# A vision tower block on eight cores: scaling and casting the FFN weights on ScalarE, one clipping pass on VectorE, and new instruction orders

## The chip, the cores and the metric

One Trainium2 chip, 8 cores, the same program on each of them, with 16 of the 128 images each. The metric is the device time of one execution in microseconds, taken on the slowest core. Lower is better.

## What is computed

Each image of 3 x 224 x 224 is cut into 196 patches of 768 values. The reference computes, in float32:

```
h = patches @ W.T + b                                  # 196 tokens of 256
h = h + attn(layernorm(h))                             # local heads (8 x 16) on 128 columns, global heads on
                                                       # tokens compressed by 4, softmax gate between the two
h = h + ffn(layernorm(h))

def weight_quant(w):                                   # for w_gate, w_up (1024 x 256) and w_down (256 x 1024)
    scale = 1.0 / clip(mean(abs(w)), 1e-05)
    return clip(round(w * scale), -1.0, 1.0) / scale
def act_quant(x):
    scale = 127.0 / clip(max(abs(x), axis=-1), 1e-05)
    return clip(round(x * scale), -128.0, 127.0) / scale
def bitlinear(x, w): return act_quant(x) @ weight_quant(w).T
def ffn(x): return bitlinear(silu(bitlinear(x, w_gate)) * bitlinear(x, w_up), w_down)
```

Both attentions are causal. What matters here is weight_quant: each of the three weight matrices is turned once per core into -1, 0 or 1.

## The kernel before

Each core holds 3,136 tokens (16 images of 196), in 25 tiles of 128 rows (the last has 64). A tile passes these steps: its patches are loaded (load_x, 384 KB), split on ScalarE and VectorE or GpSimd into a high and a low part (x_high, x_low), multiplied on TensorE (embed_high, embed_low; the first three tiles by embed_direct), kept (keep_h), normalised and turned (normalise1, turn_ln1, keep_ln1t). Attention goes by 20 slots, 16 images and 4 groups of four for the global heads: project_qk, project_v, compress and project_global make queries, keys and values; high_part, rest_part and low_part split them into three bfloat16 parts; spread_part and spread_global write these to their places by DMA; score and negated_max find the row maxima, which turn_shifts, keep_shifts and place_shifts bring to the queries; scores_t and exp make the transposed weights, cut_future masks them, and weigh, turn_out, divide, turn_heads and project_out finish. Then the FFN by tiles: turn_z, up (gate and up projection), silu, product, scale_product, quantise, turn_prod (a DMA transpose), keep_prod_t, down, scale_down, add_residual, store.

Nothing loops at run time. Each engine's program is a long hand-written list of calls of such helpers (about 550 on TensorE, 460 on VectorE, 420 on ScalarE, 230 on GpSimd, and 156 on the DMA queue of SyncE), and each engine works through its list in order. A helper waits for semaphores, issues its instructions and counts up a semaphore of its own. In the list of TensorE stand further waits between the calls. So the order of a list decides what is late behind what. keep_warm (L607) is filler on TensorE: four matmuls of a constant into a free bank, 20 times in the list. Four of them stand at the start, the other 16 towards the end (from L1766 on).

The weights of the FFN come in late and are prepared between other work, for j = 0, 1, 2 (gate, up, down):

- load_weight(j), L338: one DMA of 1,024 KB into w_raw[j], which is room of prod for j = 0 and 2, of pr_room for j = 1. The third waits until the first has been clipped (raw_free).
- sum_weight(j), L2562 on VectorE: sum of magnitudes by partition; weight_total(j), L589 on TensorE: their sum over partitions; scale_weight(j): the mean and two reciprocals on VectorE.
- clip_weight(j, step), on VectorE alone: step 0 (L2522, a helper's line) multiplies by the scale and takes the minimum with 1, in place, in float32; step 1 (L2523) takes the maximum with -1 and writes int16, which rounds, into w_cl (room of p16); step 2 (L2588) casts int16 to bfloat16 into w_up or w_dn.

up(0) waits on TensorE for clipped to reach 4, quantise(0) on ScalarE for 6.

Of the kernel before, what the change touches and what calls it, by code (L numbers as in the profile page):

```python
# [9 lines left out]
ALU = mybir.AluOpType  # L10
ACT = mybir.ActivationFunctionType
# [121 lines left out]
def free(engine, semaphore, value):  # L133
# [7 lines left out]
    w_hi_ready w_lo_ready raw_free raw_sum tot_ps scaled clipped wo_ps wo_ready bo_ready ocb ones_set one_rows_set zeroed  # L141
# [11 lines left out]
def build(nc, a, out):  # L153
    ctx = ExitStack()
    with ctx:
# [154 lines left out]
        def _(sp):  # L310
# [124 lines left out]
            load_x(12)  # L435
# [7 lines left out]
            spread_global(0, 1, False)  # L443
            load_x(14)
            key_ones()
# [9 lines left out]
            load_x(17)  # L455
# [6 lines left out]
            place_shifts(4)  # L462
            spread_global(1, 1, True)
            spread_global(1, 0, True)
            spread_global(1, 0, False)
            load_x(18)
            spread_global(1, 1, False)
            spread_part(6, True)
            spread_part(6, False)
            load_x(20)  # L470
# [3 lines left out]
            load_x(19)  # L474
            place_shifts(6)
            spread_part(7, False)
            turn_prod(1)
            turn_prod(2)
            place_shifts(7)
            load_x(22)  # L480
            place_shifts(8)
            store(0)
            load_x(23)
            turn_prod(3)
            store(1)
            load_x(21)
            place_shifts(9)
            turn_prod(4)
            store(2)
            spread_part(8, True)  # L490
            load_x(24)
            turn_prod(5)
            store(4)
            spread_part(9, True)
            spread_part(9, False)
# [5 lines left out]
            store(3)  # L501
            turn_prod(7)
            spread_global(2, 0, False)
            spread_part(10, True)
            spread_part(11, False)
            turn_prod(8)
            store(5)
            spread_part(10, False)
            spread_part(11, True)
            turn_prod(9)  # L510
            place_shifts(10)
            store(6)
            turn_prod(10)
            place_shifts(11)
            store(9)
            store(7)
            place_shifts(12)
            place_shifts(13)
            turn_prod(11)
# [4 lines left out]
            place_shifts(14)  # L524
            spread_global(3, 0, True)
            spread_global(3, 1, True)
            spread_global(3, 0, False)
            spread_global(3, 1, False)
            spread_part(14, True)
# [5 lines left out]
            store(8)  # L535
            turn_prod(12)
            place_shifts(17)
            turn_prod(13)
            store(10)
            place_shifts(18)  # L540
# [3 lines left out]
            store(11)  # L544
            turn_prod(16)
            store(13)
            store(12)
            turn_prod(17)
            turn_prod(18)
            store(14)  # L550
            turn_prod(19)
            store(15)
# [3 lines left out]
            turn_prod(21)  # L556
            store(18)
            turn_prod(22)
            store(20)
            turn_prod(23)  # L560
            store(19)
# [11 lines left out]
        def _(pe):  # L573
# [257 lines left out]
            def up(t, half, b_gate, b_up):  # L831

                pe.wait_ge(S["zt_ready"], t + 1)
                if t == 0:
                    pe.wait_ge(S["clipped"], 4)
# [15 lines left out]
            keep_warm(0, 0)  # L851
            keep_warm(3, 1)
            keep_warm(1, 2)
            keep_warm(2, 3)
            embed_direct(0, 4)
            embed_direct(1, 5)
            embed_direct(2, 6)
            embed_high(3, 7)
            embed_low(3, 7)
            embed_high(4, 0)  # L860
            embed_low(4, 0)
            embed_high(5, 1)
            embed_high(6, 2)
            turn_ln1(0, 3)
# [2838 lines left out]
```

## Time and profile before

| | us |
|---|---|
| median of 3 runs | 339.39 (339.34 to 339.63) |
| the profiled execution, its own time | 337.37 |
| its span, slowest core (6) | 335.7 |
| spans of the eight cores | 328.0 to 335.7 |
| TensorE busy | 312.5 (93%), 3,150 matmuls |
| VectorE busy | 270.4 (81%) |
| ScalarE busy | 239.3 (71%) |
| GpSimd busy | 228.4 (68%) |
| DMA | 37.55 MB, mean 112 GB/s |

PE is TensorE, PEld its weight loads, DVE VectorE, ACT ScalarE, POOL GpSimd, and SPq the DMA queue of SyncE. The span runs on one core from the first instruction to the last; the execution's time also holds what lies around it. Lines are those of the kernel before; where a helper issues for many callers (L2519, L2522, L2523, L1895) the tile tells which it is. In a row of a timeline, what stands in brackets is the idle time of the engine just before the instruction, and what ended it; "issue" there means that no wait of the program accounts for it. PEclk is the clock granted to TensorE, as a share of full speed: 1.00 is 2.4 GHz, 0.50 is 1.2 GHz.

### The profile page before, as it was taken

What the parts mean: (1) busy time and instruction counts of PE and PEld (TensorE: products, weight loads), DVE (VectorE), ACT (ScalarE), POOL (GpSimd) and SP (SyncE); (2) the same over time, 40 slices, a digit from 0 to 9 for tenths busy, and PEclk for the clock granted to TensorE, in tenths of its full rate; (3) what the DMA queues carried; (4) which work ended last, traced back from release to release, by engine and by line L of the source; (5) the groups of instructions that cost most, each with busy time, mean ns of one, the idle gap of its engine ahead of it and who ended that gap; (6) DMA issues with size and microseconds to landing.
All of it is one profiled execution on the core that took longest, in us unless ns stands there. A gap on an engine that the chain in (4) does not pass through costs nothing. (4 is left out here: it accounts for less than half of the span.)

```text
span 335.7 us, 9279 instructions; the slowest of 8 cores (328.0 to 335.7 us)
## 1 busy us (share of the span) xinstructions
PE 312.5 (93%) x3150; PEld 236.3 (70%) x3150; DVE 270.4 (81%) x707; ACT 239.3 (71%) x492; POOL 228.4 (68%) x459
## 2 busy tenths in 40 slices
PE   7799988989998998999999999999998998899788
PEld 3698977768877676777786767788765875645344
DVE  0388697965698989897879999847999899989981
ACT  0447444265467897999889777684898889998862
POOL 6039999784887776678888676878837638458313
PEclk9999999995999999999999999999999999999999
DMA  6876996493444654146245485145336201324343
GB/s 175 211 216 187 318 201 138 94 231 110 88 81 114 133 118 75 38 112 98 63 122 96 116 149 97 53 88 78 68 76 126 51 2 34 78 67 90 86 110 87
DMA packets 57745, 37.55 MB, mean 112 GB/s; under 512 B 37106, under 2 KB 53858, under 8 KB 57314
## 3 DMA queue, kind: packets, MB, share of 16 engines
q1 hardware_dynamic: 57698, 36.95, 48.5%
q8 instruction: 26, 0.43, 0.6%
q14 instruction: 21, 0.17, 0.2%
HBM read 15.02 MB, written 3.21 MB: 54 GB/s over the span
## 5 line engine op out<-in xcount | busy, mean ns | idle before, releaser
L2649 DVE TENSOR_REDUCE nmax<-bank 68x2 f32<-68x392 f32 (+2 forms) x104 | 58.7, 589 | 3.9 <-PE bank L715 2.1
L2006 ACT ACTIVATE pt<-bank 128x392 f32<-128x392 f32 (+2 forms) x112 | 47.8, 471 | 18.9 <-PE bank L755 14.7
L840 PE MATMUL bank<-w_up,zt 128*128 128x512 bf16 (+1 forms) x200 | 49.7, 379 | 3.3 <-ACT zt L2061 2.4
L2072 ACT ACTIVATE sg<-bank,au 128x512 f32<-128x512 f32 (+1 forms) x50 | 33.5, 686 | 7.4 <-PE bank L840 4.5
L2519 DVE TENSOR_TENSOR prod<-bank,sg 128x512 f32<-128x512 f32 (+1 forms) x50 | 33.1, 679 | 2.9 <-ACT sg L2072 2.5
L617 PE MATMUL bank<-w_hi,x_hi 128*128 128x256 f32 (+1 forms) x132 | 34.4, 297 | 1.0 <-ACT x_hi L1918 1.0
L840 PEld LDWEIGHTS bank<-w_up,zt 128*128 128x128 bf16 (+1 forms) x200 | 17.5, 98 | 22.0 <-issue 5.0
L3382 POOL TENSOR_TENSOR x_lo<-xt,x_hi 128x768 fp32r<-128x768 f32 (+1 forms) x18 | 32.5, 1805 | 0.1
L3366 POOL TENSOR_SCALAR_AFFINE_SELECT pt<-pt 128x1024 f32<-128x1024 f32 (+1 forms) x32 | 28.7, 909 | 5.3 <-ACT pt L2006 5.1
L620 PE MATMUL bank<-w_lo,x_hi 128*128 128x256 f32 (+1 forms) x132 | 32.1, 281 | 0.0
L3408 POOL TENSOR_TENSOR res<-res,h 128x256 f32<-128x256 f32 (+1 forms) x25 | 18.3, 736 | 19.9 <-ACT res L2091 19.9
L2082 ACT ACTIVATE p<-prod,pq 128x1024 int16<-128x1024 f32 (+1 forms) x25 | 28.7, 1149 | 3.5 <-DVE pq L2785 3.3
L1918 ACT CAST x_hi<-xt 128x768 fp32r<-128x768 f32 (+1 forms) x22 | 17.9, 819 | 18.0 <-DMA xt<-in_x 16.4
L2780 DVE TENSOR_REDUCE pq<-prod 128x1 f32<-128x1024 f32 (+1 forms) x25 | 30.2, 1208 | 0.6
L848 PE MATMUL bank<-w_dn,ptt 128*128 128x256 bf16 (+1 forms) x200 | 26.0, 273 | 2.8 <-DVE ptt L2792 2.2
L617 PEld LDWEIGHTS bank<-w_hi,x_hi 128*128 128x128 f32 (+1 forms) x132 | 24.6, 186 | 2.0 <-issue 1.3
L3293 POOL TENSOR_TENSOR ve<-mv,eps 128x1 f32<-128x1 f32 (+2 forms) x34 | 6.9, 202 | 27.9 <-DVE mv L2612 22.9
L848 PEld LDWEIGHTS bank<-w_dn,ptt 128*128 128x128 bf16 (+1 forms) x200 | 18.7, 98 | 9.2 <-issue 3.4
L620 PEld LDWEIGHTS bank<-w_lo,x_hi 128*128 128x128 f32 (+1 forms) x132 | 24.6, 186 | 0.2
L3391 POOL TENSOR_TENSOR pr_room<-pr_room,gw 128x256 f32<-128x256 f32 (+1 forms) x25 | 16.9, 674 | 10.5 <-DVE gw L2519 10.5
L607 PE MATMUL bank<-still 128*128 128x512 bf16 x80 | 21.3, 407 | 1.5 <-DVE still L2527 1.0
L3296 POOL TENSOR_TENSOR rs<-ve,half_neg 128x1 f32<-128x1 f32 (+2 forms) x34 | 21.9, 643 | 0.0
(171 smaller groups left out, 882.7 us busy)
## 6 DMA issues: line engine op xcount, KB each, us to landing
xt<-in_x SPq DMA_DIRECT2D x23, 384.0 KB, 6.0
ks<-part SPq DMA_DIRECT2D x48, 98.0 KB, 3.6
qs<-part SPq DMA_DIRECT2D x48, 98.0 KB, 3.6
out<-res SPq DMA_DIRECT2D x24, 128.0 KB, 2.0
gqs<-gpart SPq DMA_DIRECT2D x24, 49.0 KB, 2.2
gks<-gpart SPq DMA_DIRECT2D x24, 49.0 KB, 2.6
prod<-in_ffn_gate SPq DMA_DIRECT2D x1, 1024.0 KB, 9.6
pr_room<-in_ffn_up SPq DMA_DIRECT2D x1, 1024.0 KB, 15.7
```

Of the source, the lines that this page charges most:

```text
L617: mm(o, x_hi[:, t % XB, k, 0:n], w_hi[:, k, :], start=(k == 0), stop=False)
L620: m = mm(o, x_hi[:, t % XB, k, 0:n], w_lo[:, k, :], start=False, stop=False)
L840: m = mm(bank[b][0:n, :], zt[:, t % 2, k, 0:n], w_up[:, k, c:c + HALF], start=(k == 0), stop=(k == 1))
L848: m = mm(bank[b][0:n, 0:E], ptt[:, t % 2, k, 0:n], w_dn[:, k, :], start=(k == 0), stop=(k == NK - 1))
L2006: act.activation(dst, src, ACT.Exp, scale=HD ** -0.5).then_inc(S["exp_ready"], 1)
L2072: act.activation(sg[0:n, half, :], bank[b][0:n, :], ACT.Silu, scale=au[0:n, s, 0, i:i + 1]).then_inc(S["sg_ready"], 1)
L2082: act.activation(p16[0:n, t % 2, :], prod[0:n, t % 2, :], ACT.Copy, scale=pq[0:n, t % 4, 3:4]).then_inc(S["p16_ready"], 1)
L2519: return dve.tensor_tensor(o, x0, x1, op)
L2649: dve.tensor_reduce(o, i, AX_X, ALU.max, negate=True).then_inc(S["s_read"], 1)
L2780: dve.tensor_reduce(pq[0:n, b, 0:1], prod[0:n, t % 2, :], AX_X, ALU.max, apply_absolute_value=True).then_inc(S["pmax_ready"], 1)
L3366: pool.affine_select(out=m, in_=m, compare_op=ALU.is_ge, fill=0.0, base=0, pattern=[[0, m.shape[1]], [1, m.shape[2]]], channel_multiplier= ...
L3382: pool.tensor_tensor(x_lo[:, t % XB, :, 0:n], xt[:, t % XT, :, 0:n], x_hi[:, t % XB, :, 0:n].bitcast(F32), ALU.subtract).then_inc(S["x_lo_ ...
```

## The change

It has two parts. The first moves two of the three passes over each FFN weight from VectorE to ScalarE. ScalarE multiplies the raw weight by its scale in place (scale_raw). VectorE takes minimum and maximum in one pass and writes int16 (clip_weight). ScalarE casts to bfloat16 (cast_weight). Two semaphores, raw_scaled and weight_cast, take the place of clipped.

```diff
+            def scale_raw(j):
+
+                act.wait_ge(S["scaled"], 3 * j + 3)
+                act.activation(w_raw[j], w_raw[j], ACT.Copy, scale=w_scale[:, j:j + 1]).then_inc(S["raw_scaled"], 1)
+
+            def cast_weight(j):
+
+                dst = (w_up[:, :, 0:INNER], w_up[:, :, INNER:], w_dn[:, :, :].rearrange("p c e -> p (c e)"))
+                act.wait_ge(S["raw_free"], j + 1)
+                cl = w_cl if j == 2 else w_cl.rearrange("p (k c) -> p k c", k=2)
+                act.copy(dst[j], cl).then_inc(S["weight_cast"], 1)
...
-            def clip_weight(j, step):
...
-                if step == 0:
-                    dve.wait_ge(S["scaled"], 3 * j + 3)
-                    ts(w_raw[j], w_raw[j], w_scale[:, j:j + 1], 1.0, ALU.mult, ALU.min).then_inc(S["clipped"], 1)
-                elif step == 1:
-                    dve.wait_ge(S["clipped"], 2 * j + 1)
-                    free(dve, S["clipped"], 2 * j)
-                    ts(w_cl, w_raw[j], -1.0, None, ALU.max).then_inc(S["raw_free"], 1)
-                else:
-                    dve.wait_ge(S["raw_free"], j + 1)
-                    cl = w_cl if j == 2 else w_cl.rearrange("p (k c) -> p k c", k=2)
-                    dve.tensor_copy(dst[j], cl).then_inc(S["clipped"], 1)
+            def clip_weight(j):
+
+                dve.wait_ge(S["raw_scaled"], j + 1)
+                free(dve, S["weight_cast"], j)
+                ts(w_cl, w_raw[j], 1.0, -1.0, ALU.min, ALU.max).then_inc(S["raw_free"], 1)
```

up(0) now waits for weight_cast 2 and quantise(0) for weight_cast 3.

The second part replaces the lists of all five engines, with the same calls otherwise: the same 3,150 matmuls, 233 copies and 25 transposes by DMA, and 20 keep_warm. The orders differ nearly everywhere, but only locally: a call moves by some places, and the FFN tiles stand at the same points beside the attention slots as before. The parts that the text speaks of, first the DMA queue (all its list up to the first spread_part):

```diff
             load_tok(0)
-            load_tok(2)
             load_first(0)
             load_tok(1)
+            load_first(2)
             load_first(1)
-            load_first(2)
+            load_tok(2)
+            load_bias_tok()
             load_x(1)
             load_x(2)
-            load_bias_tok()
             load_x(3)
             load_qkv()
             load_x(4)
             load_x(5)
+            load_x(7)
             load_x(6)
-            load_x(7)
+            load_x(8)
+            load_comp()
+            load_x(9)
+            load_proj()
+            load_x(10)
             load_weight(0)
-            load_x(8)
-            load_proj()
-            load_x(9)
-            load_comp()
-            load_x(10)
             load_x(11)
+            load_x(12)
             load_weight(1)
             spread_part(1, True)
-            load_x(12)
```

Later on it, load_x(15), load_x(17), load_x(16) in a row behind place_shifts(2) become load_x(15), load_x(16); load_x(17) comes behind place_shifts(4).

TensorE, without the waits between: weight_total(0) moves from ahead of the second project_qk to ahead of embed_high(12), weight_total(1) from ahead of embed_high(12) into the first scores, with a keep_warm behind it, and weight_total(2) from behind weigh(1) to behind weigh(2). Three keep_warm stand at the start instead of four, one stands behind weight_total(1), and 16 towards the end; behind the last down there is one instead of three. Around the first weighings:

```diff
-            weigh(0, 4)
-            scores_t(1, 2, 0)
-            turn_ln1(10, 5)
-            turn_out(0, 6)
-            scores_t(1, 3, 3)
-            turn_ln1(11, 2)
-            weigh(1, 4)
-            weight_total(2, 5)
+            scores_t(1, 2, 7)
+            turn_ln1(10, 3)
+            scores_t(1, 3, 0)
+            turn_shifts(2, 5)
+            weigh(0, 1)
+            weigh(1, 7)
+            turn_out(0, 5)
+            turn_ln1(11, 3)
```

ScalarE gets six calls more. Their surroundings:

```
high_part(3,5) scale_raw(0) keep_values(1,6) x_high(13) cast_weight(0) keep_ln1t(7,0) keep_ln1t(8,1) keep_ln1t(9,2)
scale_raw(1) high_part(4,1) x_high(14) exp(0,0,2)
...
keep_out(2,1) scale_raw(2) x_high(15)
...
high_global(1,3) cast_weight(1) keep_out(3,4)
...
silu(0,1,3) cast_weight(2) silu(1,0,3) keep_heads(4,5) quantise(0)
```

VectorE has three clip_weight instead of nine: clip_weight(0) stands behind sum_weight(1) and rest_part(2), clip_weight(1) between rest_part(4) and the last maximum of slot 2, clip_weight(2) in slot 5. sum_weight(0) stands behind keep_h(9) instead of behind moments1(5). fill_ones (two memsets) now comes ahead of fill_still, on which the first keep_warm waits.

## Rows read from the trace of the kernel before

**Rows 1.** Spans and mean granted clock of two cores, the slowest and the fastest

```profile
core 6: 335.7 us, clock 0.990
core 7: 328.0 us, clock 1.000
```

**Rows 2.** Core 6 by stretch: PE, PEld, DVE, ACT, POOL busy us (xinstructions), clock, DMA share, GB/s

```profile
30.00:60.00 30.00, 27.36 (x206) 24.45 (x205) 23.45 (x46) 13.45 (x35) 28.75 (x42) 1.00 0.84 206
60.00:90.00 30.00, 28.31 (x369) 23.23 (x368) 21.07 (x49) 14.53 (x35) 21.09 (x40) 0.89 0.59 135
...
120.00:300.00 180.00, 172.50 (x1944) 129.84 (x1943) 159.14 (x440) 152.53 (x312) 128.53 (x260) 1.00 0.39 80
300.00:336.00 36.00, 30.02 (x171) 15.46 (x168) 26.67 (x72) 24.02 (x40) 15.68 (x35) 1.00 0.41 94
```

**Rows 3.** Who waited for whom, 30 to 60 us: us in total, times, longest us

```profile
ACT x_hi L1918 <- DMA xt<-in_x: 9.0, 4, 4.9
...
PE bank L638 <- POOL ln L3316: 1.0, 1, 1.0
...
PE bank L617 <- ACT x_hi L1918: 0.9, 2, 0.5
PE bank L589 <- DVE w_sum L2562: 0.8, 1, 0.8
```

**Rows 4.** Timeline of GpSimd (POOL), core 6: start us, us, instruction

```profile
33.99 1.82 POOL L3341 TENSOR_TENSOR part<-rest,zero 128x392 bf16<-128x392 f32 x1
...
41.67 0.84 POOL L3341 TENSOR_TENSOR part<-rest,zero 128x392 bf16<-128x392 f32 x1
...
55.32 1.52 POOL L3316 TENSOR_SCALAR ln<-h,rs,nb 128x256 f32<-128x256 f32 x1
```

**Rows 5.** Timeline of VectorE (DVE), core 6, the same stretch

```profile
32.88 2.23 DVE L2522 TENSOR_SCALAR prod<-prod,w_scale 128x2048 f32<-128x2048 f32 x1
...
53.91 2.51 DVE L2523 TENSOR_SCALAR p<-pr_room 128x2048 int16<-128x2048 f32 x1
```

**Rows 6.** Timeline of TensorE, core 6, second weighing and first output projection

```profile
73.81 0.75 PE L776 MATMUL bank<-pt,vg 49*32 49x49 f32 x49
76.12 0.55 PE L776 MATMUL bank<-pt,vg 49*32 49x49 f32 x15 [1.57 <-issue]
...
91.21 0.41 PE L819 MATMUL bank<-w_o,aot 128*128 128x130 f32 x2
```

**Rows 7.** Timeline of TensorE, core 7, first and second weighing, first output projection

```profile
67.40 0.87 PE L784 MATMUL bank<-pt,va 128*32 128x196 f32 x16
...
71.02 1.19 PE L776 MATMUL bank<-pt,vg 49*32 49x49 f32 x64
...
84.36 0.49 PE L819 MATMUL bank<-w_o,aot 128*128 128x130 f32 x2
```

**Rows 8.** Core 6 by stretch, columns as in rows 2

```profile
78.00:80.00 2.00, 2.00 (x15) 1.66 (x14) 1.38 (x2) 0.89 (x2) 1.57 (x5) 0.50 0.08 25
```

**Rows 9.** Groups by shape: busy us, mean ns | idle us before

```profile
L2082 ACT ACTIVATE p<-prod,pq 128x1024 int16<-128x1024 f32 x24 | 27.6, 1148 | 1.8 <-DVE pq L2785 1.6
...
L2053 ACT ACTIVATE z<-pr_room,zq 128x256 int16<-128x256 f32 x24 | 12.0, 511 | 1.1 <-DVE zq L2749 1.1
...
L2522 DVE TENSOR_SCALAR prod<-prod,w_scale 128x2048 f32<-128x2048 f32 x2 | 3.7, 1832 | 0.0
...
L2523 DVE TENSOR_SCALAR p<-prod 128x2048 int16<-128x2048 f32 x2 | 3.0, 1488 | 0.0
...
L2523 DVE TENSOR_SCALAR p<-pr_room 128x2048 int16<-128x2048 f32 x1 | 2.5, 2511 | 0.0
...
L2588 DVE CAST w_up<-p 128x2048 bf16<-128x2048 int16 x2 | 1.6, 794 | 0.0
```

**Rows 10.** DMA issues: count, KB each, median us from issue to landing

```profile
prod<-in_ffn_gate SPq DMA_DIRECT2D x1, 1024.0 KB, 9.6
pr_room<-in_ffn_up SPq DMA_DIRECT2D x1, 1024.0 KB, 15.7
```

More of the change, by code:

```diff
@@ L2124, in _ @@
             x_high(12)
-            keep_ln1t(7, 6)
-            keep_ln1t(8, 4)
-            setup()
-            high_part(2, 2)
-            x_high(13)
-            high_part(3, 7)
-            keep_values(1, 0)
-            keep_ln1t(9, 0)
-            high_part(4, 7)
+            high_global(0, 6)
+            high_part(2, 4)
+            keep_values(0, 3)
+            high_part(3, 5)
+            scale_raw(0)
+            keep_values(1, 6)
+            x_high(13)
+            cast_weight(0)
@@ new lines, in _ @@
+            high_part(5, 2)
+            exp(2, 0, 7)
+            exp(2, 1, 5)
+            exp(2, 2, 0)
+            exp(2, 3, 2)
+            exp(2, 4, 1)
+            exp(2, 5, 7)
+            keep_ln1t(12, 7)
+            keep_heads(0, 0)
+            keep_out(2, 1)
+            scale_raw(2)
+            x_high(15)
+            keep_heads(1, 7)
+            high_part(6, 1)
+            keep_heads(2, 0)
+            keep_values(2, 4)
+            exp(3, 0, 5)
+            keep_compressed(1, 3)
@@ L2171, in _ @@
+            exp(3, 1, 7)
+            exp(3, 2, 4)
+            exp(3, 3, 5)
+            exp(3, 4, 1)
             gate_exp(0)
+            exp(3, 5, 7)
             high_global(1, 3)
-            x_high(16)
-            high_part(7, 0)
-            exp(4, 0, 2)
-            keep_values(2, 7)
-            exp(4, 1, 3)
-            exp(4, 2, 2)
-            keep_out(3, 5)
-            exp(4, 3, 4)
-            exp(4, 4, 7)
+            cast_weight(1)
+            keep_out(3, 4)
+            high_part(7, 5)
@@ L2286, in _ @@
-            keep_ln1t(17, 1)
-            x_high(21)
-            keep_ln1t(18, 1)
+            scale_down(4, 4)
+            keep_out(9, 6)
+            x_high(21)
+            keep_heads(8, 4)
+            high_part(9, 1)
+            quantise_ln2(6)
+            keep_ln1t(16, 6)
+            keep_heads(9, 4)
+            keep_ln1t(17, 2)
+            quantise_ln2(7)
+            keep_z(6, 6)
+            quantise(5)
+            keep_z(7, 1)
+            keep_ln1t(18, 4)
             gate_exp(3)
-            silu(6, 0, 2)
@@ L2368, in _ @@
+            exp(12, 1, 6)
+            exp(12, 2, 1)
+            exp(12, 3, 6)
+            keep_out(11, 5)
+            exp(12, 4, 3)
+            exp(12, 5, 1)
+            high_part(13, 7)
+            keep_heads(10, 5)
+            keep_out(12, 0)
+            keep_ln1t(22, 2)
+            keep_heads(11, 4)
+            exp(13, 0, 5)
+            keep_ln1t(23, 3)
+            exp(13, 1, 7)
+            keep_heads(12, 4)
+            exp(13, 2, 1)
+            exp(13, 3, 6)
             keep_ln1t(24, 0)
-            exp(13, 4, 1)
@@ L2383, in _ @@
+            exp(14, 0, 4)
+            exp(14, 1, 2)
+            keep_values(6, 6)
+            exp(14, 2, 1)
+            exp(14, 3, 7)
+            exp(14, 4, 6)
             normalise2(12)
@@ L3563, in _ @@
             cut_future(9, 1)
+            factors1(23)
+            normalise1(23)
             factors1(24)
```

2951 lines of the change are left out of this document (1454 added, 1497 removed).

## The prediction, written before the changed kernel was run

> **What bounds the kernel now.** I read the spans by core first. All eight cores run the same list, yet core 6 needs 335.7 us and core 7 needs 328.0 [rows 1]. The metric is that of the slowest core, so the question is what a slow core loses that a fast one does not. Then the busy times by stretch [rows 2]. TensorE is busy 27.4 of 30 us from 30 to 60 us and 172.5 of 180 us from 120 to 300 us. It is the bound nearly everywhere, by the number of its matmuls, and the change leaves that number alone. VectorE is busy 23.5 of 30 us, then 21.1 of 30, ScalarE 13.5 and 14.5 of 30. These are the stretches in which the FFN weights are prepared, so neither engine is the limit there. GpSimd is: 28.8 of 30 us between 30 and 60 us. In the last 36 us VectorE (26.7) and ScalarE (24.0) stand high against TensorE's 30.0, of which part is filler.
>
> So time can come only from TensorE's idle time and from its clock. The waits between 30 and 60 us [rows 3]: TensorE waited 0.9 us for x_hi, and ScalarE, which makes x_hi, waited 9.0 us for the loads of x; 0.8 us for the sum of a weight; 1.0 us for a normalised tile from GpSimd. GpSimd was late because it ran slowly: part took 1.82 us at 33.99 and 0.84 us at 41.67, and ln took 1.52 us for 256 columns, where part has 392 [rows 4]. The slow ones lie under VectorE's passes over a weight, 2.23 us at 32.88 and 2.51 us at 53.91 [rows 5].
>
> Then the largest single loss. On core 6 the second weighing starts at 73.81 us, stops after 49 of its 64 matmuls, idles 1.57 us with no wait of the program to account for it, and goes on at 76.12 us [rows 6]. On core 7 the same 64 run through [rows 7]. From this weighing to the first output projection core 6 needs 91.21 - 73.81 = 17.4 us and core 7 84.36 - 71.02 = 13.3 us, so 4.1 us are lost. 1.6 of them are the stop. The other 2.5 lie under a granted clock of 0.50, that is 1.2 GHz, which shows right behind the stop [rows 8], and what the engine did just before was to idle for the 1.57 us.
>
> **The change part by part.** *The passes.* VectorE loses three scalings at 1.83 us, three clips of together 3.0 + 2.5 = 5.5 us, and three casts at 0.79 us (the row of two casts, taken for all three) [rows 9]: 5.5 + 5.5 + 2.4 = 13.4 us. It gets three clips with both bounds. No row shows one of these on such a tile; by the one-sided clip they take 5.5 us together, since the bytes are the same, and at most 5.5 us by the scaling, which has two operations too. I take 5.5. VectorE is relieved of 7.9 us. ScalarE gets six passes over 2,048 columns. Its 1,024 columns took 1.148 us and its 256 columns 0.511 us [rows 9], so 0.83 ns a column, and 2,048 come to 2.0 us, 12.0 us for six. It has 16.5 and 15.5 us of idle time in the stretches from 30 to 90 us [rows 2], and 9.0 us of it stood ahead of the casts of x [rows 3]. I cost them at nothing. What they can hold up is what stands behind them in ScalarE's list: keep_values(1) and x_high(13) behind scale_raw(0), keep_ln1t(7) to (9) behind cast_weight(0), high_part(4) and exp(0,0) behind scale_raw(1). TensorE would wait for any of those up to 2.0 us, once for each, if ScalarE had no slack there. Bounds 0 and +4.1 us, the second being 12.0 - 7.9.
>
> The Trainium skill, in "ScalarE: Activation LUTs", section "Rules for kernel authors", speaks against this part: max, min, add and mul belong on VectorE, not on ScalarE. What that would make of the time is the fourth rival below.
>
> *GpSimd.* With two passes of three gone from VectorE, GpSimd's slow operations return to their short form. For part that is 1.82 - 0.84 = 1.0 us, for ln something like it, and TensorE's wait of 1.0 us for ln goes [rows 3, 4]. Bounds 0 and -2.0 (two such operations, both on the path). I take -1.0.
>
> *The loads.* The weight of the gate, 1,024 KB, goes behind the tiles 8, 9 and 10, and that of up behind tile 12. At 206 GB/s [rows 2] a megabyte is 5 us of this core's transfers, so these tiles can land up to 5 us earlier, and the 0.9 us for x_hi goes. Both weight_total calls stand later in TensorE's list, so the 0.8 us for the sum goes as well. I take -1.7. The other end is that the gate lands late. Before, gate needed 9.6 us and up, issued into a fuller queue, 15.7 us [rows 10]. If gate now takes the 15.7 us, sum_weight(0), which waits for it, holds up keep_h(10) behind it on VectorE, for up to the difference of 6.1 us, some of which TensorE would see. Bounds -2.7 (all three waits of rows 3) and +3.
>
> *The start.* b_tok, the order of the first six pieces and the memsets ahead of fill_still: the bytes ahead of tile 3 are the same, and the filler only bridges the wait for data. 0, with bounds of 1.0 either way, the size of the largest wait of rows 3.
>
> *Filler.* One keep_warm less ahead, two less behind the last down, more between. Where TensorE waits anyway they cost nothing. 0.
>
> *All other order.* The FFN tiles stand at the same points beside the attention slots, so no stage is moved past another. From 120 to 300 us TensorE idles 7.5 us [rows 2]. A new order can remove or add half of that: bounds of 3.7 us either way, and 0 taken.
>
> *The stop in the second weighing.* It stays. The burst of loads at that time is one tile smaller, but two weighings now follow each other directly. 0 taken; the rivals carry both ends.
>
> **The sum**: -1.0 - 1.7 = -2.7 us. The profiled execution took 337.37 us with a span of 335.7, and would go to 334.7. The median of the runs is 339.39, 2.0 above the profiled one; I take the same difference off it: **336.7 us**. Some 0.2% (0.7 us) is what a measurement of this kernel can tell from no change.
>
> **The rivals.** *No stop, no low clock.* With fewer bytes in flight (tile 17 is no longer in the burst) all cores run like core 7 through the second weighing. For it: core 7 shows that the same list can do so [rows 7], so it takes little. Against: the same 64 matmuls still come in a rush. Price -1.6 - 2.5 on top: -6.8, 332.6 us.
>
> *The relief was never on the path.* Waits of 0.9, 0.8 and 1.0 us vanish, and TensorE waits as long one step further on, since the next link of each chain is as late. For it: none of the engines that are relieved is at its limit but GpSimd, and what follows after 120 us is the same work. 339.4 us.
>
> *A longer stop in the second weighing.* This one ends slower. On core 7 the first weighing starts at 67.40 us and the second at 71.02 us, 3.6 us apart [rows 7]; now nothing stands between them, so about 1.2 us, the length of one weighing. If TensorE is waiting there for something that comes at its own time, whatever the matmuls do, the idle time grows by 3.6 - 1.2 = 2.4 us, and a stop of 4.0 us should lengthen the stretch at 0.50 by half, 1.2 us. -2.7 + 3.6 = +0.9: 340.3 us. It decides once the growth and the half of it for the clock outweigh the 2.7 us: growth of 1.8, a stop of 3.4 us. Against: all other engines have the 3.6 us still, and fewer bytes are in flight.
>
> *ScalarE becomes the limit*, the rule of ScalarE's page as a mechanism of this kernel: the 12.0 us lie ahead of exp and the casts of x, and what they take more than VectorE loses, 4.1 us, comes onto the path. -2.7 + 4.1 = +1.4: 340.8 us. Against: 30 us of idle time on ScalarE from 30 to 90 us.
>
> **How the numbers follow.** Forecast 0.42, no stop 0.16, no relief 0.16, longer stop 0.18, ScalarE 0.08. That makes faster 0.58, same 0.16, slower 0.26. The range goes from the fast rival, 332.6, to 341.2: the forecast with the 3.7 us of the other orders reaches 340.4, and the slowest rival 340.8 with a little of the late gate on top. The forecast's own range, by those 3.7 us, is 333.0 to 340.4.
>
> **What the profile after would show.** Right: part on GpSimd at 0.84 to 0.95 us and ln well under 1 us between 30 and 60 us; no wait of TensorE for w_sum or ln there; six ScalarE passes near 2.0 us; VectorE near 262.5 us in sum and ScalarE near 251; the first output projection of the slowest core 2 to 3 us ahead of 91.2; from there to the end the same 244 us. Wrong: the first output projection as late as before, or the distance from it to the end changed by more than 2 us, which would put the cause in the orders behind. The longer stop would show as idle time over 3 us ahead of a matmul of L776's kind. The late gate would show as a wait of VectorE for prod from in_ffn_gate of several us. ScalarE as the limit would show as waits of TensorE for x_hi, lnq or pt between 40 and 80 us right behind a pass of 2.0 us.

## The result: 1.8 per cent slower, and the profile after

The kernel after takes 345.55 us in the median (4 runs, 344.01 to 354.83), beside 339.51 us for the kernel before on the same chip. The ratio is 1.0181 with a 95% interval of 1.0136 to 1.0226, some 6 us. The forecast was 336.7 us with a range from 332.6 to 341.2. It was wrong in sign. In some executions the cores of one die are granted a lower clock (the one of 354.83 us, and below cores 6 and 7 of e18's profile, at 0.913), and the ratios leave these out.

The profiled execution took 344.01 us. Spans of two cores of it, the slowest and the fastest:

```profile
core 4: 342.3 us, clock 0.990
core 7: 337.2 us, clock 0.990
```

Against [rows 1], the slowest core lost 6.6 us and the fastest 9.2, and the fastest now has the mean clock of the slow one. The stretches of core 4, columns as in [rows 2]:

```profile
30.00:60.00 30.00, 28.05 (x212) 25.01 (x211) 17.05 (x42) 16.73 (x36) 24.39 (x38) 1.00 0.84 204
60.00:90.00 30.00, 26.50 (x363) 21.44 (x362) 19.79 (x52) 17.08 (x39) 19.87 (x42) 0.89 0.57 128
120.00:300.00 180.00, 172.31 (x1954) 129.79 (x1953) 161.31 (x439) 152.05 (x311) 128.67 (x262) 1.00 0.38 82
```

From 30 to 60 us the change did what was forecast: VectorE went from 23.5 to 17.1 us, ScalarE from 13.5 to 16.7, GpSimd from 28.8 to 24.4, and TensorE is busier (28.1 for 27.4). The passes, groups by shape (busy us, mean ns, idle us before):

```profile
L2056 ACT ACTIVATE prod<-prod,w_scale 128x2048 f32<-128x2048 f32 x2 | 4.0, 2004 | 0.5 <-DVE w_inv L2597 0.4
L2063 ACT CAST w_up<-p 128x2048 bf16<-128x2048 int16 x2 | 3.8, 1898 | 0.0
L2546 DVE TENSOR_SCALAR p<-prod 128x2048 int16<-128x2048 f32 x2 | 2.4, 1206 | 0.0
```

Forecast were 2.0 us for each pass of ScalarE, and 1.83 for VectorE's clip, which took 1.21. GpSimd's operations are short again, beside 1.82 and 1.52 us in [rows 4] (timeline of core 4):

```profile
36.43 0.84 POOL L3350 TENSOR_TENSOR part<-rest,zero 128x392 bf16<-128x392 f32 x1 [1.01 <-DVE rest L2635]
...
47.40 0.56 POOL L3325 TENSOR_SCALAR ln<-h,rs,nb 128x256 f32<-128x256 f32 x1
```

Of TensorE's waits of [rows 3] none is left between 30 and 60 us. Others stand there (who waited for whom, core 4):

```profile
DVE w_sum L2586 <- DMA prod<-in_ffn_gate: 1.4, 1, 1.4
...
PE bank L648 <- ACT lnr L1946: 0.9, 1, 0.9
...
PE bank L670 <- issue: 0.8, 1, 0.8
```

So the loss must lie elsewhere. To find it I took from TensorE's timeline of every core the start of the first matmul of some calls that both lists have. The table gives the distance between neighbours in us, as the median over the eight cores (worked out from the traces; the first column also has the latest core). The later rows are experiments told below.

| kernel | to embed_high(3) | to score(0,0) | to scores_t(0,0) | to project_out(0) | to up(0,0) | to up(9,0) | to up(12,0) | to up(21,0) | to the end |
|---|---|---|---|---|---|---|---|---|---|
| before | 15.5, 17.2 | 53.1 | 11.4 | 23.2 | 18.2 | 82.4 | 52.9 | 63.7 | 26.8 |
| after | 17.8, 20.9 | 56.1 | 10.1 | 24.6 | 20.6 | 81.6 | 55.2 | 66.0 | 25.8 |
| e1 | 15.9, 16.6 | 53.8 | 9.5 | 23.4 | 18.1 | 82.2 | 53.0 | 64.2 | 26.5 |
| e5 | 16.1, 17.1 | 55.5 | 9.9 | 24.9 | 20.7 | 81.7 | 55.3 | 66.0 | 25.8 |
| e6 | 16.1, 18.4 | 55.3 | 9.7 | 23.3 | 19.1 | 81.4 | 55.1 | 66.0 | 25.8 |
| e7 | 16.4, 20.2 | 53.7 | 11.4 | 23.3 | 18.2 | 82.2 | 52.9 | 64.5 | 26.8 |
| e12 | 15.9, 16.6 | 51.9 | 9.5 | 21.5 | 17.9 | 83.0 | 53.0 | 64.5 | 26.4 |
| e16 | 15.5, 16.4 | 53.8 | 11.4 | 23.2 | 19.6 | 82.6 | 52.9 | 64.5 | 26.8 |
| e17 | 15.9, 16.8 | 53.5 | 9.5 | 23.3 | 17.9 | 83.0 | 53.0 | 66.0 | 25.8 |
| e18 | 15.5, 16.6 | 55.9 | 10.3 | 24.8 | 19.1 | 81.3 | 53.3 | 66.0 | 25.8 |

(Score(0,0) is counted from the start of the record.)

The first columns scatter between profiles of the same orders: score(0,0) came at 51.9 to 55.1 us (mean 53.3) in eight profiles that have the order of the kernel before or of e1 up to there, at 55.3 to 57.4 (56.0) in six with that of the kernel after, and at 55.3 to 55.9 (55.6) in three more with the orders of the kernel after, in which b_tok goes later. The columns to up(0,0) and to up(12,0) repeat within 0.4 us, the others behind them within 1.

The kernel after loses in four places: some 2.5 to 3 us up to the first scores, less 1.3 just behind; 2.4 us between the first output projection and the first up; 2.3 us around up(12); 2.3 us from there to up(21), less 1.0 at the end, which the slowest core doesn't get back (below).

**The first place.** Timeline of TensorE on core 6 of the kernel after, the direct embedding of tiles 0, 1 and 2, and two stretches of that core:

```profile
7.64 1.99 PE L600 MATMUL bank<-pt,xt 128*128 128x256 f32 x8 [0.60 <-DMA xt<-in_x]
13.16 8.11 PE L600 MATMUL bank<-pt,xt 128*128 128x256 f32 x24 [3.52 <-DMA xt<-in_x]
```

```profile
7.00:10.00 3.00, 2.04 (x9) 1.44 (x8) 0.96 (x1) 2.19 (x3) 0.00 (x0) 1.00 1.03 64
10.00:13.00 3.00, 0.00 (x0) 0.00 (x0) 0.76 (x2) 0.00 (x0) 0.00 (x0) 0.79 0.87 199
13.00:16.00 3.00, 2.84 (x7) 2.31 (x8) 0.53 (x1) 0.49 (x1) 0.00 (x0) 0.50 0.96 378
```

The same matmuls on core 6 of the kernel before:

```profile
12.08 5.45 PE L600 MATMUL bank<-pt,xt 128*128 128x256 f32 x24 [1.51 <-DMA xt<-in_x]
```

In the kernel after TensorE waits 3.52 us for tile 1 of x on core 6, and then runs at half clock: 24 matmuls take 8.11 us, while on core 4, which waited 1.51 us, they took 5.45. Ahead of tile 1 SyncE now issues b_tok (timeline of SyncE's queue, core 4 of the kernel after):

```profile
3.61 0.43 SPq L323 DMA_DIRECT2D b_tok<-in_b_tok  x1
4.08 3.14 SPq L351 DMA_DIRECT2D xt<-in_x  x3
```

b_tok has 128 KB, one row repeated for all 128 partitions. It needed 8.6 us to its landing on core 4. On core 6 it was under way from 3.6 us on for 8.5 us: the stretch from 7 to 10 us moved 64 GB/s at a full share of the DMA engines, those behind it 199 and 378.

**The second place.** Timelines of VectorE, GpSimd and TensorE, core 4 of the kernel after:

```profile
107.05 2.72 DVE L2757 TENSOR_SCALAR zq<-zq 128x3 f32<-128x3 f32 x1
...
109.90 0.87 DVE L2546 TENSOR_SCALAR au<-zq,w_inv 128x3 f32<-128x3 f32 x1
```

```profile
107.13 1.82 POOL L3391 TENSOR_TENSOR x_lo<-xt,x_hi 128x768 fp32r<-128x768 f32 x1
108.91 0.84 POOL L3350 TENSOR_TENSOR part<-rest,zero 128x392 bf16<-128x392 f32 x1
109.82 0.93 POOL L3353 TENSOR_TENSOR part<-rest,part 128x392 bf16<-128x392 f32 x1
```

```profile
111.53 0.67 PE L828 MATMUL bank<-id_b,z 128*128 128x128 bf16 x4 [1.90 <-ACT z L2071]
```

An operation on three columns takes 2.72 us. It ends at 109.77, where GpSimd's second operation ends (109.75). The next small one ends at 110.77, again with GpSimd's (110.75). They belong to the chain zq, z, turn_z, up(0), and TensorE waits 1.90 us for z. In the kernel before low_part(7), the two part operations, stood behind three other steps. There, on core 6, the operation took 1.12 us and TensorE waited 0.27 us (VectorE, then TensorE):

```profile
106.35 1.12 DVE L2742 TENSOR_SCALAR zq<-zq 128x3 f32<-128x3 f32 x1
```

```profile
108.48 0.29 PE L828 MATMUL bank<-id_b,z 128*128 128x128 bf16 x2 [0.27 <-ACT z L2053]
```

All cores agree: 1.10 to 1.12 us on the eight of the kernel before, 2.70 to 2.72 on the eight of the kernel after.

**The third place** is the same chain of a later batch (VectorE, GpSimd, TensorE, core 4 of the kernel after):

```profile
244.59 1.26 DVE L2757 TENSOR_SCALAR zq<-zq 128x3 f32<-128x3 f32 x1
...
245.97 0.88 DVE L2546 TENSOR_SCALAR au<-zq,w_inv 128x3 f32<-128x3 f32 x1
```

```profile
244.98 0.84 POOL L3350 TENSOR_TENSOR part<-rest,zero 128x392 bf16<-128x392 f32 x1
245.90 0.93 POOL L3353 TENSOR_TENSOR part<-rest,part 128x392 bf16<-128x392 f32 x1
```

```profile
212.79 0.41 PE L638 MATMUL bank<-id_f,ln 128*128 128x128 f32 x2 [0.64 <-POOL ln L3325]
...
230.72 0.30 PE L638 MATMUL bank<-id_f,ln 64*128 64x64 f32 x2 [0.45 <-POOL ln L3325]
...
247.61 0.27 PE L828 MATMUL bank<-id_b,z 128*128 128x128 bf16 x2 [0.96 <-ACT z L2071]
```

**The end** is shorter by 1.0 us in the median, but not where it counts. The last transpose by DMA landed 2.6 to 2.7 us after its issue on all 64 cores of the eight profiles that end in the orders of the kernel before. In the twelve that end in those of the kernel after it took 3.5 us or more on 34 of 96 cores, three of them in the kernel after itself, where core 4, the slowest, is one. VectorE, then TensorE, core 4 of the kernel after:

```profile
337.11 0.29 DVE L2807 CAST ptt<-pti 128x512 bf16<-128x512 int16 x1 [3.56 <-DMA pti<-p]
```

```profile
337.45 1.06 PE L848 MATMUL bank<-w_dn,ptt 128*64 128x256 bf16 x8 [1.76 <-DVE ptt L2807]
```

Core 4 needs 27.5 us from up(21,0) to its end, not 25.8, and that is more than the 26.8 of the kernel before. What in the new order delays the transpose was not tried.

**The weighings** did not cost the slow core anything, but the fast one. TensorE, core 4, then core 7:

```profile
74.83 0.80 PE L776 MATMUL bank<-pt,vg 49*32 49x49 f32 x55
77.19 0.40 PE L776 MATMUL bank<-pt,vg 49*32 49x49 f32 x9 [1.56 <-issue]
...
92.20 0.39 PE L819 MATMUL bank<-w_o,aot 128*128 128x130 f32 x2
```

```profile
71.46 0.81 PE L776 MATMUL bank<-pt,vg 49*32 49x49 f32 x55
74.10 0.40 PE L776 MATMUL bank<-pt,vg 49*32 49x49 f32 x9 [1.83 <-issue]
...
89.26 0.39 PE L819 MATMUL bank<-w_o,aot 128*128 128x130 f32 x2
```

From the second weighing to the first output projection core 4 needs 92.20 - 74.83 = 17.4 us, exactly as core 6 did before [rows 6], and core 7 17.8 instead of 13.3 [rows 7].

The stop has moved from behind the 49th matmul of the weighing to behind the 55th, but that is the same place in TensorE's program. In the twenty profiles of this case a stop of over 0.3 us stands in this weighing on 99 of the 160 cores, each time ahead of the 584th matmul (the 583rd where a record is missing), and TensorE goes on 1.3 to 1.9 us after the end of a 16 KB packet of the queue that loads instructions. In e8 below, with four more matmuls at the start, it stands four earlier in the weighing, behind the 51st. So TensorE seems to wait for its next instructions and not for data; what makes them late was not tested.

### The profile page after: what moved, and what is told of

The parts are those of the page before. It is cut to its first block and busy times, and to the rows that moved or that the text cites. A ratio compares the mean times of both kernels' runs of the same rounds, so it can differ in the third digit from the quotient of the medians.

```text
span 342.3 us, 9286 instructions; the slowest of 8 cores (337.2 to 342.3 us)
## 1 busy us (share of the span) xinstructions
PE 313.6 (92%) x3150; PEld 236.6 (69%) x3150; DVE 264.6 (77%) x701; ACT 251.0 (73%) x498; POOL 226.4 (66%) x459
## 5 line engine op out<-in xcount | busy, mean ns | idle before, releaser
L2664 DVE TENSOR_REDUCE nmax<-bank 68x2 f32<-68x392 f32 (+2 forms) x104 | 59.4, 589 | 5.6 <-PE bank L715 3.3
L2012 ACT ACTIVATE pt<-bank 128x392 f32<-128x392 f32 (+2 forms) x112 | 47.0, 471 | 8.1 <-PE bank L755 5.7
L3391 POOL TENSOR_TENSOR x_lo<-xt,x_hi 128x768 fp32r<-128x768 f32 (+1 forms) x18 | 33.6, 1872 | 4.6 <-PE bank L628 2.3
L3375 POOL TENSOR_SCALAR_AFFINE_SELECT pt<-pt 128x1024 f32<-128x1024 f32 (+1 forms) x32 | 28.8, 912 | 8.7 <-ACT pt L2012 8.6
L840 PEld LDWEIGHTS bank<-w_up,zt 128*128 128x128 bf16 (+1 forms) x200 | 17.8, 97 | 22.2 <-issue 3.5
L3417 POOL TENSOR_TENSOR res<-res,h 128x256 f32<-128x256 f32 (+1 forms) x25 | 18.6, 746 | 20.9 <-ACT res L2109 20.7
L620 PEld LDWEIGHTS bank<-w_lo,x_hi 128*128 128x128 f32 (+1 forms) x132 | 24.6, 186 | 0.3
L1924 ACT CAST x_hi<-xt 128x768 fp32r<-128x768 f32 (+1 forms) x22 | 17.8, 816 | 8.7 <-DMA xt<-in_x 7.0
L607 PE MATMUL bank<-still 128*128 128x512 bf16 x80 | 22.0, 419 | 2.1 <-DVE still L2551 1.9
L3302 POOL TENSOR_TENSOR ve<-mv,eps 128x1 f32<-128x1 f32 (+2 forms) x34 | 8.9, 261 | 21.9 <-DVE mv L2627 18.0
L2543 DVE TENSOR_TENSOR h<-bank,b_tok 128x256 f32<-128x256 f32 (+1 forms) x25 | 10.4, 414 | 14.3 <-PE bank L628 8.1
```

The lines of the kernel that those rows point to most:

```text
L620: m = mm(o, x_hi[:, t % XB, k, 0:n], w_lo[:, k, :], start=False, stop=False)
L840: m = mm(bank[b][0:n, :], zt[:, t % 2, k, 0:n], w_up[:, k, c:c + HALF], start=(k == 0), stop=(k == 1))
L2012: act.activation(dst, src, ACT.Exp, scale=HD ** -0.5).then_inc(S["exp_ready"], 1)
L2543: return dve.tensor_tensor(o, x0, x1, op)
L2664: dve.tensor_reduce(o, i, AX_X, ALU.max, negate=True).then_inc(S["s_read"], 1)
L3375: pool.affine_select(out=m, in_=m, compare_op=ALU.is_ge, fill=0.0, base=0, pattern=[[0, m.shape[1]], [1, m.shape[2]]], channel_multiplier= ...
```

## The experiments

Ratios are against the kernel before, run beside each one on the same chip, with 95% intervals. Theory O: the new orders cost the time, the moved passes nothing. Its parts came to be called B (b_tok), P (GpSimd holds VectorE up) and R (the rest of the orders).

**e1, the passes alone, and e2, the passes taken back.** e1 is the kernel before with six calls put into ScalarE's list and three clips for nine on VectorE:

```diff
 keep_ln1t(6, 7)
+scale_raw(0)
...
 x_high(11)
+cast_weight(0)
...
 keep_values(1, 0)
+scale_raw(1)
...
-clip_weight(1, 0)
-clip_weight(0, 2)
...
-clip_weight(1, 1)
...
```

> The kernel before with its own orders; only the scaling and the cast of the three FFN weights go to ScalarE, put into idle stretches of its list, and one clip stays on VectorE. Theory O (the orders cost the 6 us, the moved passes are hidden): 339.5 us, within 1 us of the kernel before. Rival S (the six passes of 2 us on ScalarE are the cost): 345 us. A relief of GpSimd and of TensorE's short waits, as the prediction had it: 338.5 us.

e2, on VectorE's list of the kernel after (ScalarE's six calls go):

```diff
-clip_weight(0)
+clip_weight(0, 0)
+clip_weight(0, 1)
 moments1(9)
+clip_weight(0, 2)
...
```

> The kernel after with its own orders, but with scaling, clip in two steps and cast of the three weights on VectorE again, put near where its single clip stood. Theory O: 345.5 us, within 1.5 us of the kernel after. Rival S: 339.5 to 341 us.

e1: 0.9973 (0.994 to 1.0007). e2: 1.0236 (1.0195 to 1.0276). The passes are not the cost: alone they are worth about 0.9 us, with an interval that touches 1, and the kernel after without them is no better, rather 0.5 per cent worse, with overlapping intervals. Rival S falls. Where e1 gains is seen in the table: 9.5 us and not 11.4 behind the first scores. (In the orders of the kernel after there is no such gain: 10.1 us with the passes on ScalarE, and 10.1 with them on VectorE again in e2.) On core 3 of the kernel before TensorE waited there for ln, and on core 3 of e1 no longer (waits between 30 and 60 us, before and then the whole list of TensorE's waits in e1):

```profile
PE bank L638 <- POOL ln L3316: 1.7, 1, 1.7
```

```profile
PE bank L589 <- DVE w_sum L2580: 2.1, 1, 2.1
...
PE bank L617 <- ACT x_hi L1918: 0.6, 1, 0.6
...
PE bank L670 <- DMA w_qkv<-in_w_qkv: 0.6, 1, 0.6
```

**e3 and e4, half of each.** Every engine's list is made of two:

```
e3: calls of e1 ahead of down(0), then all others in the order of after
e4: calls of after ahead of down(0), then all others in the order of e1
```

Behind the seam the banks are renumbered to fit those still held.

> Every engine's list in the order of e1 up to what stands ahead of the first down (about 121 us), and from there in the order of the kernel after, with ScalarE's passes. Theory O, by the milestones of the two traces: the slowest core of the kernel after was 3.3 us later up to there and 3.4 us behind it, so 339.5 + 3.4 = 343 us. If all of the loss lies in the start: 339.5 us. If all lies behind: 345.5 us.

> The reverse of e3: the kernel after's orders up to what stands ahead of the first down, and then the orders of the kernel before. Theory O: 339.5 + 3.3 = 343 us. If all of the loss lies in the start: 345.5 us. If all lies behind: 339.5 us.

e3: 1.0032 (0.9993 to 1.0072), some 2 us above e1. e4: 1.017 (1.0128 to 1.0211). Most of the loss seemed to lie in the start. But e4 loses something at its seam: up(0,0) to up(9,0) takes 83.6 us in it, 81.6 in the kernel after. So the two don't add up, and e4 alone shows nothing of the rest.

**e5 to e8, single steps.** e5 moves one line in the kernel after, e6 one more:

```diff
 load_tok(2)
-load_bias_tok()
 load_x(1)
 load_x(2)
+load_bias_tok()
...
 x_low(16)
-low_part(7)
 split_shifts(5)
 x_low(17)
 split_shifts(6)
 factors1(13)
+low_part(7)
```

> The kernel after with one line moved on SyncE's queue: b_tok is loaded behind the tiles of x numbered 1 and 2, as before the change, and no longer ahead of them. Theory B (b_tok, which goes slowly, holds x tile 1 back, TensorE idles 1.5 to 3.5 us there and on some cores runs at half clock behind it): x tile 1 lands near 10 to 12 us and not at 13.1, embed_high(3) starts on the slowest core near 16 to 17 us and not at 18 to 21, the time falls by 2.5 to 4 us, to 341.5 to 343. Rival (the order of the pieces of w_tok and x, or the shorter filler, makes the late start): 345.5, as the kernel after.

> e5 and one more line moved: GpSimd's low_part(7) goes behind split_shifts(6) and factors1(13), where it stood before the change. Theory P (small operations of VectorE wait until a running operation of GpSimd ends, so that ln2_scales(0) took 2.7 us for 3 columns and the first z came late): that operation takes 1.1 to 1.9 us, from project_out(0) to up(0,0) it is 19 us and not 20.5, and the time is 1 to 1.5 us below e5. Rival (what is late there is caught up by the first down anyway): within 0.5 us of e5.

e7 is e5's move the other way round in the kernel before (load_bias_tok ahead of load_x(1)). e8 restores the start of the filler in the kernel after:

```diff
+keep_warm(0, 7)
 keep_warm(3, 0)
...
-fill_ones()
 fill_still()
+fill_ones()
```

> The kernel before with b_tok loaded ahead of tiles 1 and 2, as after the change, nothing else. Theory B: x tile 1 lands 2 to 3 us later, the start of embed_high(3) too, and the time rises by 2.5 to 4 us, ratio 1.007 to 1.012. Rival (the pieces or the filler): ratio 1.000.

> The kernel after with the start of TensorE's filler as before: the memset of still ahead of that of ones, and a fourth group of four filler matmuls. Rival F (the shorter filler lets TensorE idle and fall to half clock at the start): no half clock between 10 and 19 us on any core, and the time falls by 1 to 3 us. Theory B: x tile 1 lands as late as in the kernel after, 345 us, at most 1 us less.

e5: 1.0195 (1.0164 to 1.0226). e6: 1.0119 (1.008 to 1.0158). e7: 1.0077 (1.0039 to 1.0115). e8: 1.0243 (1.021 to 1.0276).

e7 bears theory B out: one line costs 0.8 per cent, 2.6 us. The median over the cores shows little of it (score(0,0) at 53.7 us, not 53.1), as the cost falls on a few: cores 5 and 7 came to embed_high(3) at 20.2 and 19.8 us and had spans of 341.4 and 337.8, the other six came by 16.6 and had spans of 333.9 or less. Both also stopped for over 1.8 us in the second weighing, so not all of that is b_tok's. Core 5 of e7, TensorE:

```profile
13.39 7.13 PE L600 MATMUL bank<-pt,xt 128*128 128x256 f32 x24 [3.68 <-DMA xt<-in_x]
```

e5 does not, in the time: embed_high(3) comes 1.7 us earlier in the median and 3.8 on the latest core, but score(0,0) only 0.6 (0.4 in the means above) and project_out(0) not at all. What was won at the start was waited for behind it. And core 4 of e5 still waited 2.17 us for tile 1: in the order of the pieces of x and w_tok, which e5 left as it was, the last piece of w_tok also stands nearer to it. e8 clears the filler: core 0 had four groups of it, waited 2.62 us for tile 1 and ran at 0.50 from 13 to 16 us all the same. The rival F falls.

e6 bears theory P out: 0.76 per cent below e5, forecast were 1 to 1.5 us, measured 2.6 with an uncertainty of over 1 us, and 1.6 in the table (19.1 against 20.7). The table also has e6 some 2 us earlier at the first output projection, ahead of all that the moved step touches, so 1.6 is the safer size of theory P's part. On all eight cores the operation went from 2.7 to 1.9 us. VectorE and TensorE, core 1 of e6:

```profile
106.61 1.91 DVE L2757 TENSOR_SCALAR zq<-zq 128x3 f32<-128x3 f32 x1
```

```profile
109.62 0.67 PE L828 MATMUL bank<-id_b,z 128*128 128x128 bf16 x4 [0.44 <-ACT z L2071]
```

**e9 to e11, where in the start.** e9 is the kernel after itself. e10 and e11 are made as e3, with the seam at the first project_qk and at the first project_out, and e6's orders behind it.

> The kernel after, unchanged, beside the kernel before on one chip, as a base for e5 to e11. Expected: ratio 1.018 as in the result, 1.0145 to 1.0225.

> Orders of e1 on every engine up to what stands ahead of the first project_qk (about 28 us), from there the orders of e6 (after, with low_part(7) later). Theory L (in the orders of after up to 40 us TensorE waits for normalised tiles and lnr, some 1.5 to 3 us, of which the part ahead of project_qk(0) is 1 to 1.5): ratio 1.008, against 1.012 of e6. Rival (nothing is lost ahead of 28 us but through b_tok): ratio 1.012. If all that is left of the start lies here: 1.003.

> Orders of e1 up to what stands ahead of the first project_out (about 91 us), with the weighings apart, from there the orders of e6. Expected by e3 (the same with the cut at 121 us, 1.003): 1.003. If the orders of after lose something between 91 and 121 us beside the clash of VectorE and GpSimd: more than 1.006. The difference to e10 is what 28 to 91 us cost, the two weighings next to each other among it: 0.3 to 0.5 per cent if the stop and the half clock on all cores matter, 0 if they don't.

e9: 1.019 (1.0149 to 1.023). e10: 1.0151 (1.0101 to 1.0201). e11: 1.0107 (1.0054 to 1.0161). Neither came out as theory L or e3 had it, and the intervals overlap with e6's. e10 fits its rival best (1.012 lies in its interval): the orders of e1 ahead of 28 us alone, with b_tok late, don't bring the start back. e11 should have been e3's equal and was 0.75 per cent above it. Behind the seam the distances agree (to up(12,0) 55.2, to up(21,0) 66.0 in both); what differs is the part that both have in common, score(0,0) at 55.1 us in e11's profile and at 52.6 in e3's. So the start scatters by more than these two could tell, and they decide little.

**e12, a version that beats the kernels before and after.** e1 with two lines moved, so that VectorE's chain is free of the long subtraction:

```diff
-x_low(16)
 split_shifts(5)
+x_low(16)
...
-load_x(20)
 place_shifts(5)
 spread_part(7, True)
 turn_prod(0)
+load_x(20)
```

> e1 (orders of before, ScalarE's passes), with GpSimd's x_low(16) behind split_shifts(5) and SyncE's load of tile 20 behind the first turn of prod, so that VectorE's ln2_scales(0) doesn't wait for the long subtraction. Theory P: its operation takes 0.2 us instead of 1.1, the first up starts up to 1 us earlier, and the time is 0.3 to 1 us below e1: ratio 0.995 to 0.996. Rival: ratio 0.9973 as e1.

e12: 0.9931 (0.9898 to 0.9963), 2.3 us below the kernel before. VectorE, core 7:

```profile
104.11 0.17 DVE L2751 TENSOR_SCALAR zq<-zq 128x3 f32<-128x3 f32 x1
```

The operation shrank as expected, though the first up came only 0.2 us nearer to the first output projection. The gain over e1 (0.4 per cent) is larger than that accounts for and lies within the intervals.

**e13 to e16.** e13: orders of e12 ahead of up(12), those of after behind. e14: orders of after ahead of up(3), those of e1's list (before) behind. e15: after ahead of the first project_qk, e1 behind. e16, in the kernel before:

```diff
 x_low(16)
+low_part(7)
 split_shifts(5)
```

> Orders of e12 on every engine up to what stands ahead of up(12) (about 242 us), then the orders of the kernel after. By the milestones, after loses 1.5 us more than before from there to weigh(19), 1.0 to up(21), and gains 1 at the end: theory R (the orders behind cost too): 1.5 to 2.5 us above e12, ratio 0.998 to 1.0005. Rival (nothing is lost behind, as e3's ratio of 1.003 suggests): 0.993.

> As e4, but with the seam at up(3) (140 us): orders of after up to there, then those of before. If e4's 1.017 came from its seam (1.7 to 2 us between up(0) and up(3)) and the start costs 3 to 4 us: ratio 1.010 to 1.012. If the start costs all: 1.017 to 1.019.

> Orders of after up to what stands ahead of the first project_qk (about 28 us, with b_tok early, the pieces and the shorter filler), then those of e1. Theory B and L: 2.5 to 4 us above e1 (0.9973): ratio 1.005 to 1.009. Rival (the early loss is caught up by 55 us, when TensorE waits for the loads of x anyway): 0.997 to 0.999.

> The kernel before with one line moved: GpSimd's low_part(7) right behind x_low(16), as after the change. Theory P: VectorE's ln2_scales(0) waits longer for GpSimd, its operation of 3 columns takes 2 to 2.8 us instead of 1.1, the way from project_out(0) to up(0,0) is 19 to 20 us instead of 18.2, and the ratio is 1.003 to 1.005. Rival: 1.000.

e13: 1.0098 (1.0052 to 1.0143). e14: 1.0189 (1.014 to 1.0237). e15: 1.0253 (1.0176 to 1.0329). e16: 1.004 (0.9989 to 1.0092).

Three of these four were spoilt by their seams, or may be. In e13 up(12) took a bank that project_qk still held, and in e15 TensorE stood for a weight whose load the other list issues later (TensorE's timeline on core 1 of e13, its wait on core 0 of e15):

```profile
238.62 1.90 PE L840 MATMUL bank<-w_up,zt 128*128 128x512 bf16 x8 [1.94 <-DVE rest L2631]
```

```profile
PE bank L589 <- DVE w_sum L2583: 8.1, 1, 8.1
```

e14 takes 83.4 us from up(0,0) to up(9,0), 1.8 more than the kernel after, as e4 did; it says nothing against either theory. e16 bears P out: 19.6 us and not 18.2 to up(0,0), a ratio as expected, though its interval touches 1. VectorE and GpSimd, core 5 of e16:

```profile
107.33 1.92 DVE L2742 TENSOR_SCALAR zq<-zq 128x3 f32<-128x3 f32 x1
```

```profile
106.60 1.82 POOL L3382 TENSOR_TENSOR x_lo<-xt,x_hi 128x768 fp32r<-128x768 f32 x1
108.39 0.83 POOL L3341 TENSOR_TENSOR part<-rest,zero 128x392 bf16<-128x392 f32 x1
```

Again it ends (109.25) with the second operation of GpSimd (109.22).

**e17 and e18.** e17 is e13 with other banks, so that nothing waits at the seam. e18 is e6 with two more steps of GpSimd moved:

```diff
 factors1(20)
+normalise1(20)
 add_residual(8)
...
-low_part(14)
 split_shifts(15)
+low_part(14)
```

> e13 with the banks behind the seam chosen so that up(12) takes the same banks as in e12: no wait of 1.9 us there. Theory R (the orders of after cost 1.5 us up to weigh(19), 1.0 to up(21), and give back up to 1 at the end): ratio 0.998 to 1.002, against 0.9931 of e12 and 1.0098 of e13. Rival (all of e13's loss was the seam): 0.993 to 0.995.

> e6 (after with b_tok and low_part(7) later) with two more steps of GpSimd moved: low_part(14) behind split_shifts(15), normalise1(20) right behind factors1(20). Theory P: VectorE's ln2_scales(4) takes 0.2 to 0.5 us and not 1.26, TensorE waits 0 to 0.3 us for z ahead of up(12) and not 0.96, and 0 for ln(20) and not 0.64, the time is 1 to 1.6 us below e6: ratio 1.007 to 1.009. Rival (these waits are caught up elsewhere): 1.012.

e17: 0.9981 (0.9937 to 1.0025). e18: 1.0073 (1.0023 to 1.0124). Both came where they were expected. e17 is 1.7 us above e12: the orders behind 242 us cost that, with overlapping intervals. The table has only 0.9 of it, 66.0 us and not 64.5, less 0.6 at the end, but three cores of e17, its slowest among them, have the late transpose and lose 1.2 at the end instead. e18 is 1.6 us below e6, with overlapping intervals too, and up(12) comes 1.8 us earlier. VectorE, core 0 of e18:

```profile
237.64 0.46 DVE L2757 TENSOR_SCALAR zq<-zq 128x3 f32<-128x3 f32 x1
```

## Why the prediction was wrong, step by step

- **The passes, VectorE and ScalarE.** Right. ScalarE took 2.00 and 1.90 us a pass, 11.7 in all for 12.0 forecast, VectorE's clip 1.21 us for 1.83, and they cost nothing on the path (e1, e2). The fourth rival is out: the passes did not become the limit. By the rule of the Trainium skill, "ScalarE: Activation LUTs", section "Rules for kernel authors", a mul belongs on VectorE. The trace agrees: the scaling took 2.00 us on ScalarE against 1.83. The cast took 1.90 against 0.79. Hidden there, both cost nothing (e1). VectorE's sum is 264.6 us for 262.5 forecast, ScalarE's 251.0 for 251.
- **GpSimd, -1.0 us.** Right in the mechanism: part took 0.84 us, ln 0.56, and the wait for ln went. In the orders of the kernel before this is worth 1.9 us behind the first scores (e1), in those of the kernel after nothing (10.1 us there, and 10.1 in e2, which has the passes on VectorE).
- **The loads, -1.7 us.** The waits for x_hi and for the sum are gone, as forecast, and the late gate is harmless: 1.4 us of VectorE's time. But the forecast took these two waits as time won, and TensorE waits for lnr and others instead. Score(0,0) came 3.0 us later, not 1.7 earlier, of which 2.3 were lost already at embed_high(3). For this step the rival of a relief that is never on the path was right.
- **The start, 0.** This step failed. It counted the bytes ahead of tile 3. TensorE waits for tile 1, and ahead of tile 1 there are 128 KB more, of a slow kind. In the orders of the kernel before that costs 2.6 us (e7), beyond the bound of 1.0. In those of the kernel after, taking it back gave nothing that can be measured (e5), so the loss as a whole can't be put down to it.
- **All other order, 0 with 3.7 either way.** This step failed most. I argued that the FFN stands at the same points beside the slots, and looked no further into GpSimd's list. Two places where a step of GpSimd was moved onto VectorE's small operations cost 2.6 us (e6 against e5; 1.6 by the table) and, with a late ln, 1.6 us (e18 against e6). The orders behind 242 us cost 1.7 (e17 against e12), with the late last transpose in it. Together these are 4.9 to 5.9 of the 7.0 us by which the kernel after (1.0181) lies above e1 (0.9973), each with an uncertainty of over 1 us.
- **The stop in the second weighing, 0.** Right for the slowest core (17.4 us and 17.4). The longer stop did not come: the weighings are 1.0 us apart now, and the stop took 1.56 and 1.83 us. The rival without a stop was wrong, the other way round: core 7 now has one too. The rivals looked for its cause in the burst of loads and in the distance between the weighings; the traces tie it to a place in the instructions.
- **The signs.** The times of part, ln, the ScalarE passes and TensorE's waits came as said for right. The first output projection at 92.2 us instead of 2 to 3 us ahead of 91.2, and 250.1 us from there to the end instead of 244, are what the prediction named as wrong, with the cause it gave for that: the orders behind.

What stays open: why e5 regains nothing (between 15 and 90 us the orders of the kernel after wait at other places, which were not tried one by one; and in e5's profile five cores stop for over 1.5 us in the second weighing, in that of the kernel after three, which can hide a gain), why the last transpose comes late, the parts of the 2.3 us between up(12) and up(21), each wait of which is under 1 us, and where the start's 2.5 to 3 us lie, beyond the part of b_tok.

## What to carry to other kernels

When all orders change together with one idea, the idea may be right and the orders lose more than it gives: run the idea in the old orders first (e1 0.9973, with two lines moved 0.9931, all of it 1.0181). In an order check two things that no total shows: which piece of the first loads an engine really waits for, and which long operations of GpSimd now lie beside VectorE's short ones on the chain to TensorE. And look at the slowest core as well as at the median over the cores: the late transpose and most of what b_tok costs show on a few cores alone. A kernel put together from the halves of two orders needs its seam looked at first: one such seam cost 1.2 per cent (e13 against e17).

## What the runs showed of the hardware

A VectorE operation of three columns, 0.17 us alone (e12), took 2.72, 1.92 and 1.26 us beside GpSimd, and ended each time within 0.05 us of one of GpSimd's ends; over the two adjoining operations at 107.13 and 108.91 it was not let in between. The Trainium skill, "SBUF — State Buffer", section "Who interferes with whom", says that in a mode of VectorE that uses the ports which the two engines share, whoever issues first has them for the whole instruction, and the other fully blocks. The trace agrees, and adds that VectorE can be kept out over two of GpSimd's operations in a row.

TensorE idle for 3.52 us at 10 to 13 us was followed by a granted clock of 0.50, that is 1.2 GHz, as the stop of 1.57 us was in [rows 6, 8]; idle for 1.51 us at the same place on core 4 was not.

Two facts stand on many cores. TensorE's stop of 0.3 to 2.7 us stands ahead of its 584th matmul in every profile that has it, 1.3 to 1.9 us behind the end of a packet of instructions. And a last DMA transpose that always took 2.6 to 2.7 us to land in the orders of the kernel before took up to 4.6 us in those of the kernel after.
